# Cross-attention: scores in two row tiles of TensorE instead of one tall product

## The chip, the cores and the metric

The kernel runs on one core of a Trainium2 chip. The metric is the device time of one execution in microseconds. A core has TensorE (PE in the profile, its weight loads are PEld), VectorE (DVE), ScalarE (ACT), GpSimd (POOL) and SyncE (SP), which here only issues transfers. The engines run side by side, each takes its own instructions in the order in which they were written, and they wait for one another through semaphores. TensorE writes to eight banks of PSUM, 128 partitions by 512 floats each; the other engines read them and set them free.

## The reference, cut to what matters

Two layers are computed on a batch of 2 x 512 tokens of width 512. The first has causal self-attention with two experts, cross-attention, and a feed-forward of two experts; the second is a gated memory attention. The change lies in the first layer's cross-attention, and this is all of it:

```python
q = heads(x @ cq_w, 16, 16)                    # 2 x 512 tokens, 16 heads of width 16
k, v = split(encoder @ ckv_w, 2)               # 2 x 1024 keys, 16 heads of width 16
scores = einsum('bhqd,bhkd->bhqk', q / sqrt(16), k)
p = softmax(scores, axis=-1)
ctx = einsum('bhqk,bhkd->bhqd', p, v)
hidden = residual + ctx @ cdense_w
```

Arithmetic is float32. The kernel keeps the precision of a product of two float32 numbers by cutting each operand in a high and a low part and adding up high x high, high x low and low x high. For q and k these three stand one below the other in the contraction, 3 x 16 rows, so that one pass over TensorE does all three.

## The kernel before, in words

The stages follow each other: keys and values of the context, q, k and v of self-attention, self-attention, its output product, the queries of cross-attention, cross-attention, its output product, the feed-forward, the second layer. q, k and v of cross-attention go through scratch memory in HBM and come back as **stacks**: per unit a `q_cross` tile, a `k_cross` tile and a `v_cross` tile. A **unit** is a pair of heads of one batch entry, 16 in all (`UNITS`). Four slots hold stacks (`SLOTS`).

Softmax needs each row's maximum, and the probabilities are wanted with keys on the partitions, so the scores are computed twice.

- `scores` (L653): 128 queries x 512 keys, contraction 96 rows (48 of them zero), into one of four banks in turn (W0, W1, A1, H0). VectorE takes the maximum of each row (L1419, `half_max`).
- `max_parts`, `max_rows`: the maxima of a unit are cut in two parts, turned by four transposes (L661), copied by ScalarE to `stage_hi` (L1082) and sent by SP (L1913) as two more rows of the unit's `q_cross` stack.
- `probs` (L670): 128 keys x 512 queries, contraction 98 rows, the maximum subtracted in the same product, into one of three banks in turn (H1, H2, H3); below these are "turned scores". ScalarE takes the exponential into `probs` (L1096).
- `values` (L692): four products, v (with a column of ones for the denominator) against four blocks of probabilities, side by side in four groups of 32 columns of TensorE, into bank A0: a "quad". ScalarE copies the finished sum to `xs` (L1102).
- `turn_back` (L704): four transposes; VectorE adds the two halves of the keys (L1457, L1458), divides (L1461, L1463) and writes `cheads_out`.

The order of all this is one list of steps, `attention_steps(MT)`, which every engine walks on its own. A unit has eight steps. A step has two `scores` products and, 13 steps later in the list, two `probs` products; every second step has a quad. So 13 steps at the start have scores alone, 115 have both, 13 at the end have turned scores and quads alone. A product first waits until the reader of its bank has set it free (`claim`).

SP's queue is one for all: `store_rows`, then the stack of a later unit, seven transfers, and at `u == 2` also the first weights of the feed-forward, 2.3 MB.

Of the kernel before, what the change touches and what calls it, by code (L numbers as in the profile page):

```python
# [14 lines left out]
P = 128  # L15
# [4 lines left out]
NH = 16  # L20
# [11 lines left out]
SLOTS = {"self": 6, "cross": 4}  # L32
ONES = 96
FS = [384, 384, 384, 224]
# [32 lines left out]
def attention_steps(per_unit):  # L67

    rows_lag, values_lag = 2, 1
    lead = per_unit + 5
    n = UNITS * per_unit
    steps = []
    for x in range(lead + n + values_lag + 6):
        todo = []

        def at_end(what, since):

            u, r = divmod(since, per_unit)  # L80
            if since >= 0 and r == per_unit - 1 and u < UNITS:
                todo.append((what, u, 0))
# [3 lines left out]
        if x < n:  # L86
            todo.append(("scores", x // per_unit, x % per_unit))
        at_end("max_parts", x - 1)
        if 0 <= y < n:
            todo.append(("probs", y // per_unit, y % per_unit))  # L90
        if 0 <= v < n:
            todo.append(("values", v // per_unit, v % per_unit))
        at_end("max_rows", x - rows_lag)
        at_end("turn_back", v - 2)
        u, r = divmod(v - 4, per_unit)
        if v >= 4 and r == per_unit - 1 and u < UNITS and u % PAIRS == PAIRS - 1:
            todo.append(("context", u // PAIRS, 0))
        steps.append(todo)
# [3 lines left out]
def xattn_kernel(nc, x, ctx_in, pos, tt, ln_in_w, ln_attn_w, ln_cross_w, v_qkv, l_qkv, v_dense, l_dense,  # L102
# [41 lines left out]
    cq_scr = scratch("cq_scr", [2, C, B * L])  # L144
    ck_scr = scratch("ck_scr", [2, C, B * M])
# [3 lines left out]
    with ctx:  # L149
# [21 lines left out]
        hs = keep("hs", [P, T, H], F32)  # L171
        actT_hi = keep("actT_hi", [P, KH, B * L], F32R)
        actT_lo = keep("actT_lo", [P, KH, B * L], F32R)
# [4 lines left out]
        w_row = keep("w_row", [P, H], F32)  # L178
        rot = keep("rot", [P, TB, 3 * HD // 2], F32)
# [56 lines left out]
        for kind, n_k in (("self", L), ("cross", M)):  # L236
            size = (2 * L + 2 * n_k) * 4
            q_stacks[kind] = [sb_at(f"q_{kind}{s}", [P, 2, L], F32R, area_a + s * size) for s in range(SLOTS[kind])]
            k_stacks[kind] = [sb_at(f"k_{kind}{s}", [P, 2, n_k], F32R, area_a + s * size + 2 * L * 4) for s in range(SLOTS[kind])]
            v_stacks[kind] = [sb_at(f"v_{kind}{s}", [P, 512], F32, v_at[s]) for s in range(SLOTS[kind])]  # L240
        probs = sb_at("probs", [P, 4, 2, L], F32, area_b)
        heads_out = sb_at("heads_out", [P, TB, H], F32, area_c + 8 * KB)
# [1552 lines left out]
        def _(sp):  # L1795
# [103 lines left out]
            for u in range(2, TB):  # L1899
                load_stack("self", u)  # L1900
# [126 lines left out]
```

## Time and profile before

| | |
|---|---|
| median of 3 runs | 1096.85 us (1089.13 to 1097.65) |
| profiled execution, its own time | 1101.06 us |
| its span in the profile | 1099.1 us |
| PE busy | 989.2 us, 90% |
| DVE busy | 546.4 us, 50% |
| ACT busy | 423.4 us, 39% |
| POOL busy | 195.6 us, 18% |
| granted clock of TensorE over the span | 0.93 |

All times of instructions are of the one profiled execution. "Busy" of PE is the time in which at least one product is under way; a product of 512 columns takes 0.40 us from start to end but the next one starts 0.23 us after it, so a busy PE can still take more. The cross-attention stage runs from its first `scores` at 391.6 us to the last quad at 639.75 us. Of PEclk, 1.00 is 2.4 GHz and 0.50 is 1.2 GHz.

### The profile page before, as it was taken

To read this page: it belongs to the slowest core of one execution; us is meant where nothing else is said; L and a number is where in the kernel's file an instruction comes from. 1 tells how busy PE (TensorE), PEld (TensorE's weight loads), DVE (VectorE), ACT (ScalarE), POOL (GpSimd) and SP (SyncE) were. 2 spreads that over 40 slices of the span, in tenths; PEclk is the share of its full clock that TensorE was granted. 3 is DMA by queue.
4 is the path that set the end of the run, shared out by engine and by line. 5 is a ranking of instruction groups with operands and counts; after the bars stand their busy time and mean duration, and the time that the engine had idled before them with its cause. 6 is when DMAs were issued, how large, how long until landed. Compare 5 with 4: busy or idle time off the path is not lost. (4 is left out here: it accounts for less than half of the span.)

```text
span 1099.1 us, 14308 instructions
## 1 busy us (share of the span) xinstructions
PE 989.2 (90%) x5028; PEld 718.5 (65%) x5028; DVE 546.4 (50%) x1007; ACT 423.4 (39%) x836; POOL 195.6 (18%) x197
## 2 busy tenths in 40 slices
PE   6779986999999799799999988999999887889996
PEld 5657863555556655355555458999998775667775
DVE  4446543245543477778888543222223433445543
ACT  3542311344443216466766753221113222443331
POOL 2564420005147200500000011212113000000000
PEclk9889995599999969999999989999999998699998
DMA  9914666355400472634344040102020231010000
GB/s 329 365 48 153 201 179 158 97 128 143 107 21 1 84 118 35 156 54 62 54 61 55 1 173 1 51 1 86 1 86 23 95 138 42 0 39 11 20 20 29
DMA packets 86696, 94.17 MB, mean 86 GB/s; under 512 B 22600, under 2 KB 60564, under 8 KB 86612
## 3 DMA queue, kind: packets, MB, share of 16 engines
q1 hardware_dynamic: 86432, 92.95, 32.7%
q8 instruction: 51, 0.84, 0.3%
q14 instruction: 33, 0.27, 0.1%
q0 software_dynamic: 128, 0.10, 0.0%
q10 hardware_dynamic: 52, 0.01, 0.0%
HBM read 67.61 MB, written 25.17 MB: 84 GB/s over the span
## 5 line engine op out<-in xcount | busy, mean ns | idle before, releaser
L1096 ACT ACTIVATE probs<-pair 128x512 f32<-128x512 f32 (+3 forms) x384 | 182.9, 546 | 155.7 <-PE pair L673 94.4
L501 PE MATMUL pair<-ff_hi,actT_hi 128*128 128x384 f32 (+1 forms) x280 | 99.0, 353 | 7.7 <-PEq L833 7.7
L502 PE MATMUL pair<-ff_lo,actT_hi 128*128 128x384 f32 (+1 forms) x280 | 98.3, 351 | 0.0
L503 PE MATMUL pair<-ff_hi,actT_lo 128*128 128x384 f32 (+1 forms) x280 | 98.1, 350 | 0.0
L1138 ACT ACTIVATE silu_g<-pair 128x384 f32<-128x384 f32 (+1 forms) x40 | 18.3, 458 | 195.1 <-PE pair L503 195.1
L1514 DVE TENSOR_TENSOR hid<-pair,silu_g 128x384 f32<-128x384 f32 (+1 forms) x40 | 20.7, 516 | 146.5 <-ACT silu_g L1138 146.5
L670 PE MATMUL pair<-q_cross,k_cross 98*128 98x512 f32 x256 | 88.3, 426 | 4.4 <-DMA q_cross<-stage_hi 2.8
L1419 DVE TENSOR_REDUCE half_max<-work 128x1 f32<-128x512 f32 x128 | 83.9, 682 | 11.4 <-PE work L653 11.3
L692 PE MATMUL acc<-probs,v_cross 128*32 128x512 f32 x512 | 69.0, 608 | 5.9 <-ACT probs L1096 1.1
L670 PEld LDWEIGHTS pair<-q_cross,k_cross 98*128 98x128 f32 x256 | 49.2, 195 | 32.4 <-ACT probs L1096 17.5
L1689 POOL TENSOR_TENSOR ff_lo<-ff_raw,ff_hi 128x1536 fp32r<-128x1536 f32 (+3 forms) x13 | 38.4, 2957 | 146.1 <-ACT ff_hi L986 146.1
L501 PEld LDWEIGHTS pair<-ff_hi,actT_hi 128*128 128x128 f32 x280 | 54.5, 195 | 10.7 <-issue 8.9
L653 PE MATMUL work<-k_cross,q_cross 96*128 96x512 f32 x128 | 55.3, 456 | 1.3 <-DVE half_max L1419 1.2
L502 PEld LDWEIGHTS pair<-ff_lo,actT_hi 128*128 128x128 f32 x280 | 54.5, 195 | 2.0
L503 PEld LDWEIGHTS pair<-ff_hi,actT_lo 128*128 128x128 f32 x280 | 54.4, 194 | 0.8
L686 PE MATMUL acc<-probs,v_self 128*64 128x512 f32 (+3 forms) x256 | 54.7, 510 | 0.2 <-ACT xs L1102 0.2
L670 PE MATMUL pair<-q_self,k_self 98*128 98x256 f32 (+2 forms) x128 | 50.0, 449 | 4.9 <-DMA q_self<-stage_hi 4.8
L1419 DVE TENSOR_REDUCE half_max<-pair 128x1 f32<-128x512 f32 x64 | 43.7, 683 | 15.4 <-PE pair L653 15.4
L1412 DVE TENSOR_REDUCE row_max<-work 128x1 f32<-128x128 f32 (+2 forms) x64 | 30.7, 492 | 35.4 <-PE work L647 33.4
L501 PE MATMUL acc<-ff_hi,hidT_hi 128*128 128x512 f32 x110 | 46.3, 421 | 1.8 <-DVE hidT_lo L1534 1.3
L1694 POOL TENSOR_SCALAR sum_sq<-sum_sq 128x1 f32<-128x1 f32 x24 | 5.7, 239 | 231.7 <-ACT square_out L976 231.2
L1790 POOL TENSOR_SCALAR sum_sq<-sum_sq 128x1 f32<-128x1 f32 x8 | 1.5, 191 | 240.9 <-ACT square_out L1246 240.9
(337 smaller groups left out, 2256.4 us busy)
## 6 DMA issues: line engine op xcount, KB each, us to landing
q_self<-q_scr SPq DMA_DIRECT2D x48, 128.0 KB, 3.1
k_self<-k_scr SPq DMA_DIRECT2D x48, 128.0 KB, 3.2
k_cross<-ck_scr SPq DMA_DIRECT2D x48, 128.0 KB, 4.0
cv_scr<-cv_tile SPq DMA_DIRECT2D x8, 512.0 KB, 7.1
v_scr<-v_tile SPq DMA_DIRECT2D x8, 512.0 KB, 3.6
v_self<-v_scr SPq DMA_DIRECT2D x16, 256.0 KB, 4.0
v_cross<-cv_scr SPq DMA_DIRECT2D x16, 256.0 KB, 5.0
q_cross<-cq_scr SPq DMA_DIRECT2D x48, 64.0 KB, 3.4
```

The costliest lines, as they stand in the source:

```text
L501: pe.matmul(acc, s_hi, m_hi, start=first, stop=False)
L502: pe.matmul(acc, s_hi, m_lo, start=False, stop=False)
L503: return pe.matmul(acc, s_lo, m_hi, start=False, stop=last)
L653: mm = pe.matmul(acc[:, :], qs[0:ONES, j, i * P:(i + 1) * P], ks[0:ONES, j, h * L:(h + 1) * L], start=True, stop=True)
L670: mm = pe.matmul(acc[:, first:L], ks[0:ONES + 2, j, r * P:(r + 1) * P], qs[0:ONES + 2, j, first:L], start=True, stop=True)
L686: mm = pe.matmul(acc[j * 64:(j + 1) * 64, r * P:L], vs[:, (2 * r + j) * 64:(2 * r + j + 1) * 64], probs[:, n % 4, j, r * P:L], start=(r == ...
L692: mm = pe.matmul(acc[(2 * j + h) * 32:(2 * j + h + 1) * 32, :], vs[:, (2 * (r - 1 + h) + j) * 32:(2 * (r - 1 + h) + j + 1) * 32], probs[:, ...
L1096: free(act.activation(probs[:, n % 4, j, first:L], acc[:, first:L], ACT.Exp, scale=scale), (kind, "T", u, r, j))
L1412: free(dve.tensor_reduce(row_max[:, u % 2, i, j:j + 1], acc[:, 0:(i + 1) * P], AX, ALU.max, negate=True), product)
L1419: free(dve.tensor_reduce(dst, acc[:, :], AX, ALU.max, negate=True), product)
L1514: dve.tensor_tensor(hid[:, n % 2, 0:fw], src, silu_g[:, n % 2, 0:fw], ALU.mult).then_inc(hid_done, 1)
L1689: pool.tensor_tensor(lo, raw, hi.bitcast(F32), ALU.subtract).then_inc(weights_ready[s], 1)
```

## The change

The zero rows go. A stack's 48 rows stand twice in the 128 partitions, at 0 and at 64 (`GROUPS`): the first group holds keys 0 to 511, the second keys 512 to 1023, and the queries stand in both. Each product then uses 48 (turned scores: 50) rows in one half of TensorE's rows. There are as many products as before, of as many columns.

The steps are written anew. A step has one pair of `scores`, both halves of the keys of 128 queries, into two banks that are one tile (`pair0`, `pair1` in turn), and one pair of turned scores, both halves of a block of keys. TensorE issues them by group: score and turned score of group 0, then score and turned score of group 64. Turned scores, turned maxima and `turn_back` share three banks in turn (W0, W1, A1). VectorE takes one maximum over 1024 elements instead of two over 512. A quad comes every second step, three steps after its first turned scores, on 16 buffers of probabilities instead of 8. The halves of the keys are added by TensorE: `turn_back` multiplies by `add_halves`, 64 columns of float32, instead of an identity, and VectorE's two additions go. Six slots instead of four; a stack takes nine transfers, keys apart from queries. GpSimd writes ones into 12 blocks of 32 partitions instead of zeros into 16 and ones into 4.

```diff
-SLOTS = {"self": 6, "cross": 4}
+SLOTS = 6
+GROUPS = (0, 64)
+CROWS = 3 * CHD
+CSTEPS = 2 * TB
+def cross_attention_steps():
+    lead = CSTEPS + 5
+    n = UNITS * CSTEPS
+    steps = []
+    for x in range(n + lead + 4):
+        todo = []
+        y = x - lead
+        def at(what, since, arg=0):
+            u, r = divmod(since, CSTEPS)
+            if r == 0 and 0 <= u < UNITS:
+                todo.append((what, u, arg))
+        at("max_parts", x - CSTEPS)
+        if x < n:
+            todo.append(("scores", x // CSTEPS, x % CSTEPS))
+        if 0 <= y < n:
+            todo.append(("probs", y // CSTEPS, y % CSTEPS))
+        at("max_rows", x - CSTEPS - 1)
+        last = UNITS - 1
+        if y - 14 < CSTEPS * last:
+            at("turn_back", y - 14)
+        for c in range(TB):
+            at("values", y - 2 * c - 3, c)
```

On TensorE:

```diff
+            def turn_bank():
+                turns[0] += 1
+                return (W0, W1, A1)[turns[0] % 3]
+            def turned_scores(u, r, h):
...
+                acc = claim(pe, product, turn_bank())
+                mm = pe.matmul(acc[:, :], k_stacks["cross"][slot][g:g + CROWS + 2, j, c * P:(c + 1) * P],
+                               q_stacks["cross"][slot][g:g + CROWS + 2, j, :], start=True, stop=True)
...
+                        if what == "scores":
...
+                            pair = claim(pe, score, (PR0, PR1)[r % 2])
+                            probs_now = [t for t in todo if t[0] == "probs"]
+                            for h, g in enumerate(GROUPS):
+                                mm = pe.matmul(pair[:, h, :], qs[g:g + CROWS, j, i * P:(i + 1) * P], ks[g:g + CROWS, j, :],
+                                               start=True, stop=True)
...
+                                for _, u2, r2 in probs_now:
+                                    turned_scores(u2, r2, h)
...
+                        elif what == "max_rows":
+                            turn_rows("cross", u, turn_bank())
...
+                            acc = claim(pe, product, turn_bank())
                             for i in range(TB):
+                                mm = pe.matmul(acc[:, i * 64:(i + 1) * 64], pv_out[:, u % 2, i * P:(i + 1) * P],
+                                               add_halves[:, :, :].rearrange("p j d -> p (j d)"), start=True, stop=True)
```

On VectorE, GpSimd and SyncE (the last: keys, then queries of a unit):

```diff
+                            free(dve.tensor_reduce(row_max[:, u % 2, i, j:j + 1], acc[:, :, :].rearrange("p a b -> p (a b)"),
+                                                   AX, ALU.max, negate=True), product)
...
-                for r0 in (32, 64):
-                    link(pool.memset(raw32(q_stacks["cross"][s][r0:r0 + 32, :, :]), 0.0))
-                    link(pool.memset(raw32(k_stacks["cross"][s][r0:r0 + 32, :, :]), 0.0))
+                for g in GROUPS:
+                    pool.memset(raw32(k_stacks["cross"][slot][g + 32:g + 64, :, :]), 1.0).then_inc(stack_set, 1)
...
+                for h, g in enumerate(GROUPS):
+                    keys = heads[:, :, h * L:(h + 1) * L]
+                    sp.dma_start(raw32(ks[g:g + 2 * CHD, :, :]), keys).then_inc(stack_in[slot], 16)
+                    sp.dma_start(raw32(ks[g + 2 * CHD:g + CROWS, :, :]), keys[0:CHD, :, :]).then_inc(stack_in[slot], 16)
...
+                for g in GROUPS:
+                    sp.dma_start(raw32(qs[g:g + CHD, :, :]), heads[0:CHD, :, :]).then_inc(stack_in[slot], 16)
+                    sp.dma_start(raw32(qs[g + CHD:g + CROWS, :, :]), heads).then_inc(stack_in[slot], 16)
```

What that does to TensorE's queue, first in a stretch of two steps with nothing but products and a quad, from one quad to the next. Names carry the buffer's number. L653 before and L786 after are scores, L670 and L769 turned scores, L692 and L809 the quad (here its first row). Before:

```order
L653 MATMUL work1<-k_cross1_128,q_cross1_124 128x512 [waits bank_freed1]
L653 MATMUL acc1<-k_cross1_128,q_cross1_124 128x512 [waits bank_freed5]
L670 MATMUL pair0<-q_cross0_123,k_cross0_127 128x512 [waits bank_freed7]
L670 MATMUL pair1<-q_cross0_123,k_cross0_127 128x512 [waits bank_freed8]
L653 MATMUL pair0<-k_cross1_128,q_cross1_124 128x512 [waits bank_freed9,bank_freed6,bank_freed8,bank_freed4]
L653 MATMUL work0<-k_cross1_128,q_cross1_124 128x512 [waits bank_freed0]
L670 MATMUL pair1<-q_cross0_123,k_cross0_127 128x512 [waits bank_freed9]
L670 MATMUL pair0<-q_cross0_123,k_cross0_127 128x512 [waits bank_freed7]
L692 MATMUL acc0<-probs_135,v_cross0_131 32x512 [waits bank_freed8,bank_freed7]
```

After:

```order
L786 MATMUL pair1<-k_cross3_132,q_cross3_126 128x512 [waits bank_freed3]
L769 MATMUL acc1<-q_cross2_125,k_cross2_131 128x512 [waits bank_freed5]
L786 MATMUL pair1<-k_cross3_132,q_cross3_126 128x512
L769 MATMUL work0<-q_cross2_125,k_cross2_131 128x512 [waits bank_freed0]
L786 MATMUL pair0<-k_cross4_133,q_cross4_127 128x512 [waits bank_freed2,stack_in4]
L769 MATMUL work1<-q_cross2_125,k_cross2_131 128x512 [waits bank_freed1]
L786 MATMUL pair0<-k_cross4_133,q_cross4_127 128x512
L769 MATMUL acc1<-q_cross2_125,k_cross2_131 128x512 [waits bank_freed5]
L809 MATMUL acc0<-cprobs0_143,v_cross2_137 32x512 [waits bank_freed0,bank_freed5,bank_freed1,bank_freed4]
```

Ahead of the first turned score stood two scores, now one. The fourth turned score claims the bank of the first in both (`bank_freed7` before, `bank_freed5` after).

Second, the same stretch where a unit's maxima are turned (L661 before, L743 after). Before, up to the first turned scores:

```order
L661 MATMUL acc1<-ident_52,max_parts_67 4x128 [waits bank_freed5,parts_done]
L661 MATMUL acc1<-ident_52,max_parts_67 4x128 x3
L653 MATMUL pair0<-k_cross2_129,q_cross2_125 128x512 [waits bank_freed6]
L653 MATMUL work0<-k_cross2_129,q_cross2_125 128x512 [waits bank_freed0]
L670 MATMUL pair1<-q_cross0_123,k_cross0_127 128x512 [waits bank_freed9]
L670 MATMUL pair0<-q_cross0_123,k_cross0_127 128x512 [waits bank_freed7]
```

After, up to the quad:

```order
L786 MATMUL pair1<-k_cross4_133,q_cross4_127 128x512 [waits bank_freed3]
L769 MATMUL work0<-q_cross2_125,k_cross2_131 128x512 [waits bank_freed0]
L786 MATMUL pair1<-k_cross4_133,q_cross4_127 128x512
L769 MATMUL work1<-q_cross2_125,k_cross2_131 128x512 [waits bank_freed1]
L743 MATMUL acc1<-ident_52,max_parts_67 4x128 [waits bank_freed5,parts_done]
L743 MATMUL acc1<-ident_52,max_parts_67 4x128 x3
L786 MATMUL pair0<-k_cross4_133,q_cross4_127 128x512 [waits bank_freed2]
L769 MATMUL work0<-q_cross2_125,k_cross2_131 128x512 [waits bank_freed0]
L786 MATMUL pair0<-k_cross4_133,q_cross4_127 128x512
L769 MATMUL work1<-q_cross2_125,k_cross2_131 128x512 [waits bank_freed1]
L809 MATMUL acc0<-cprobs0_143,v_cross2_137 32x512 [waits bank_freed1,bank_freed5,bank_freed0]
```

The turned maxima stood between the quad and the scores, on banks that the scores use; now they stand behind the first step's products and take the third bank of the turned scores, so that the second step's two turned scores claim the banks of the first step's two. `turn_back` (L821 after) stands in the same place one period later.

## Rows read from the trace of the kernel before

**Rows 1.** Costliest groups, 400 to 720 us: line, engine, tiles, count; busy, mean ns; idle.
```profile
L692 PE MATMUL acc<-probs,v_cross 128*32 128x512 f32 x512 | 69.0, 608 | 5.9 <-ACT probs L1096 1.1
```

**Rows 2.** Time line, one period: start us, us, engine, line, count, idle before, releaser.
```profile
571.44 0.50 PE L653 MATMUL pair<-k_cross,q_cross 96*128 96x512 f32 x1
571.55 0.19 PEld L653 LDWEIGHTS work<-k_cross,q_cross 96*128 96x128 f32 x1
571.78 0.39 PE L653 MATMUL work<-k_cross,q_cross 96*128 96x512 f32 x1
...
572.01 0.64 PE L670 MATMUL pair<-q_cross,k_cross 98*128 98x512 f32 x2
...
572.51 2.07 ACT L1096 ACTIVATE probs<-pair 128x512 f32<-128x512 f32 x4 [1.23 <-PE pair L670]
...
572.95 0.71 PE L670 MATMUL pair<-q_cross,k_cross 98*128 98x512 f32 x2
...
573.16 0.19 PEld L670 LDWEIGHTS pair<-q_cross,k_cross 98*128 98x128 f32 x1 [0.25 <-ACT probs L1096]
...
573.74 1.07 PE L692 MATMUL acc<-probs,v_cross 128*32 128x512 f32 x8
```

**Rows 3.** Waits, 400 to 640 us: who waited for whom, us in total, times, longest.
```profile
PEld pair L670 <- ACT probs L1096: 17.5, 60, 0.9
```

**Rows 4.** Time line of TensorE, one unit of 13.89 us.
```profile
478.10 1.06 PE L692 MATMUL acc<-probs,v_cross 128*32 128x512 f32 x8
479.10 0.66 PE L704 MATMUL work<-ident,xs 128*128 128x128 f32 x4
479.51 0.48 PE L653 MATMUL acc<-k_cross,q_cross 96*128 96x512 f32 x1
...
482.79 0.60 PE L661 MATMUL acc<-ident,max_parts 128*4 128x128 f32 x4
483.14 0.48 PE L653 MATMUL pair<-k_cross,q_cross 96*128 96x512 f32 x1
...
491.99 1.06 PE L692 MATMUL acc<-probs,v_cross 128*32 128x512 f32 x8
```

**Rows 5.** Costliest groups, 800 to 1099 us: a maximum over 1024 elements.
```profile
L1608 DVE TENSOR_REDUCE row_max<-pair 128x1 f32<-128x1024 f32 x8 | 9.7, 1217 | 2.7 <-ACT attn L1237 2.7
```

**Rows 6.** Time line of VectorE, the first maxima of the stage.
```profile
393.13 0.68 DVE L1419 TENSOR_REDUCE half_max<-work 128x1 f32<-128x512 f32 x1
393.73 0.68 DVE L1419 TENSOR_REDUCE half_max<-acc 128x1 f32<-128x512 f32 x1
```

**Rows 7.** Time line, a stall behind a load of weights.
```profile
443.57 1.12 SPq L1959 DMA_DIRECT2D ff_raw<-in_L_xattn_l_down_dram  x1
...
453.36 0.75 PE L670 MATMUL pair<-q_cross,k_cross 98*128 98x512 f32 x2 [2.78 <-DMA q_cross<-stage_hi]
```

**Rows 8.** Time line of TensorE, the stage's end.
```profile
625.23 1.06 PE L692 MATMUL acc<-probs,v_cross 128*32 128x512 f32 x8
...
628.05 1.07 PE L692 MATMUL acc<-probs,v_cross 128*32 128x512 f32 x8
```

**Rows 9.** Windows: us, each engine's busy us and count, PEclk, DMA share, GB/s.
```profile
180.00:190.00 10.00, 10.00 (x35) 5.04 (x34) 1.96 (x4) 3.53 (x7) 0.00 (x0) 0.50 0.44 93
...
400.00:410.00 10.00, 9.12 (x22) 5.17 (x22) 9.59 (x19) 0.80 (x2) 0.00 (x0) 0.50 0.40 121
...
630.00:640.00 10.00, 8.11 (x44) 2.97 (x48) 1.10 (x4) 6.95 (x14) 0.00 (x0) 1.00 0.01 2
```

**Rows 10.** Time line of TensorE, self-attention: two units' turned maxima at either clock.
```profile
195.80 1.01 PE L661 MATMUL pair<-ident,max_parts 128*4 128x128 f32 x4
...
211.54 1.01 PE L661 MATMUL work<-ident,max_parts 128*4 128x128 f32 x4
...
260.06 0.60 PE L661 MATMUL pair<-ident,max_parts 128*4 128x128 f32 x4
...
268.72 0.60 PE L661 MATMUL work<-ident,max_parts 128*4 128x128 f32 x4
```

More of the change, by code:

```diff
@@ L78, in at_end @@
         def at_end(what, since):
[L80 to L81 removed]
+            u, r = divmod(since, TB)
+            if since >= 0 and r == TB - 1 and u < UNITS:
                 todo.append((what, u, 0))
@@ L375, in xattn_kernel @@
         rotated = sem("rotated")
-        stack_in = [sem(f"stack_in{i}") for i in range(SLOTS["self"])]
-        rows_in = [sem(f"rows_in{i}") for i in range(SLOTS["self"])]
+        stack_in = [sem(f"stack_in{i}") for i in range(SLOTS)]
+        rows_in = [sem(f"rows_in{i}") for i in range(SLOTS)]
         parts_done = sem("parts_done")
@@ L662, in attend @@
-                            fill_done(mm, product)
+                            turn_rows("self", u, work_bank())
                         elif what == "probs":
@@ L716, in _, with turn_rows @@
-            attend("self", self_steps, TB)
+                            turn_heads("self", u, heads_out, KH, work_bank)
+            def turn_rows(kind, u, place_):
+                pe.wait_ge(parts_done, u + 1 + (0 if kind == "self" else UNITS))
+                product = (kind, "max_rows", u)
+                acc = claim(pe, product, place_)
+                for i in range(TB):
+                    mm = pe.transpose(acc[0:4, i * P:(i + 1) * P], max_parts[:, u % 2, i, :].bitcast(F32), ident[:, :])
+                fill_done(mm, product)
@@ new lines, in turn_heads @@
+            def turn_heads(kind, b, src, nk, next_bank):
+                pe.wait_ge(heads_done, (b + 1) * PAIRS + (0 if kind == "self" else UNITS))
+                for i in range(TB):
+                    product = (kind, "ctxT", b, i)
+                    acc = claim(pe, product, next_bank())
+                    for k in range(nk):
+                        mm = pe.transpose(acc[:, k * P:(k + 1) * P], src[:, i, k * P:(k + 1) * P], ident[:, :])
+                    fill_done(mm, product)
+            turns = [0]
@@ new lines, in attend_cross @@
+            def attend_cross():
+                scale = 1.0 / np.sqrt(CHD)
+                for todo in cross_steps:
+                    for what, u, r in todo:
+                        if what == "max_rows":
+                            rows_of_maxima("cross", u)
+                        elif what == "probs":
+                            c = r // 2
+                            if u >= 1 and c < TB - 1:
+                                act.wait_ge(quads_done, (TB - 1) * (u - 1) + c + 1)
+                            elif u >= 1:
+                                wait_filled(act, ("cross", "PV", u - 1))
+                            for h in range(2):
+                                acc = wait_filled(act, ("cross", "T", u, r, h))
+                                free(act.activation(cross_prob(u, r, h), acc[:, :], ACT.Exp, scale=scale),
+                                     ("cross", "T", u, r, h))
+                        elif what == "values" and r == TB - 1:
+                            take_values("cross", u)
+                        elif what == "context":
+                            for i in range(TB):
+                                act_hi(("cross", "ctxT", u, i), u * TB + i, KC)
```

510 lines of the change are left out of this document (288 added, 222 removed).

## The prediction

> **What bounds the kernel now.** The page's first table says that TensorE is busy 90% of the span. I took the costliest groups next, then the time line of the cross-attention, since the change touches that stage alone, then the waits in it. The reader is to see that a busy TensorE is not a TensorE at its limit here.
>
> A quad is one group of four products, each written as two records (512 records for 256 products) [rows 1]. From one quad to the next the list has four scores and four turned scores. One such period is 3.30 us long and falls into four pieces [rows 2, 4]: quad to what follows it 1.00 (478.10 to 479.10); first score to the second 0.34 (571.44 to 571.78); second score to the first turned score 0.23; first turned score to the quad 1.73 (572.01 to 573.74). The last piece holds a loop over ScalarE. There are three banks for turned scores, so the fourth waits until the first one's exponential is done: the first starts at 572.01, its exponential at 572.51, the fourth's weights load at 573.16, after 0.25 us of waiting for ScalarE. That is 1.15 us from the first to the fourth's load and 0.58 from there to the quad. The fourth itself starts at 573.27, since it ends at 573.66 and a product is 0.39 long. The wait for ScalarE came 60 times in the stage [rows 3]. So TensorE's own work and this loop are nearly in balance: at 0.23 us per product it would have been 0.1 us earlier.
>
> Two of a unit's four periods are longer: one has `turn_back`, four transposes in 0.41 us, one the turned maxima, 0.35 us. A unit is 13.89 us (478.10 to 491.99) [rows 4], and 115 steps of eight, 14.4 units, run so.
>
> **The change part by part.** Write S for a score, T for a turned score, t = 0 at the first S behind a quad. Sums are against the profiled execution, 1101.06 us; the median of the runs is 1096.85, and I carry differences over to it.
>
> *Plain period.* One S stands ahead of the first T instead of two. T starts at 0.34, the fourth T still claims the bank of the first, so the quad starts at 0.34 + 1.73 = 2.07 and the period ends at 3.07 [rows 2]. Between first and fourth T stand five products. In pairs, one in each half of the rows, they take three times 0.23 and are hidden in the 1.15. One at a time they take six times 0.23, 1.40 from T to T against 1.26, and the period is 3.21. So the row tiles themselves decide 0.14 us here.
>
> *Period with the turned maxima.* They take the third bank, so the second step's T claim the banks of the first step's two. The fourth T now waits for the second exponential, 0.52 us behind the first (2.07 for four) [rows 2]: load at 0.34 + 1.15 + 0.52 = 2.01, quad at 2.59, end at 3.59. In pairs the products fit: second T at 0.57, drained 0.47 later (the time from the fourth T to the quad), transposes until 1.39, S, then T at 1.73 and 1.96. One at a time the second T is at 0.81, the fourth at 2.43, the end at 3.90. Before it was 3.62.
>
> *Period with `turn_back`.* Same claims, but four float32 products of 64 columns, two records each, stand where four transposes stood. No row has such a product. Bounds: 0.41 us, as the four transposes [rows 4], and 8 x 0.19 = 1.52, eight whole weight loads [rows 2]. I take twice the transposes, 0.84, since there are eight weight loads of 128 columns and the columns that stream are half as many. Second T 0.57, drain to 1.04, products to 1.88, S, T at 2.22 and 2.45, quad 2.92, end 3.92 (bounds: 3.59, where the claim takes over, and 4.60). One at a time: 4.39. Before: 3.69.
>
> *Unit.* 2 x 3.07 + 3.59 + 3.92 = 13.65, against 13.89: 14.4 x 0.24 = **-3.5 us**. The other engines have room: VectorE eight maxima of 1.22, 9.8 [rows 5], ScalarE 16 exponentials of 0.52, 8.3, each with some small work.
>
> *Start.* 13 steps of scores wait for VectorE, which took one maximum per 0.60 us [rows 6]. One of 1024 takes 1.22 against 0.68, so 0.60 + 0.54 = 1.14 for two: 13 x 0.06 = -0.8. With two buffers instead of four it may be nothing.
>
> *End.* 13 steps without scores: 2.82 per period, turned scores and quads alone [rows 8], unchanged by the same loop. Two `turn_back` of +0.42: +0.8.
>
> *Transfers.* Each unit moves 192 KB more (the queries, twice) and issues two more transfers on SP's queue, of at most the 1.12 us each that one of the weights took [rows 7]. That is hidden: the list of waits has none for a stack, and there are six slots instead of four. If the slots didn't cover it, TensorE would wait those 2 us in a unit. At unit 2 they delay the weights of the feed-forward, behind which the rows of maxima queue; T waited 2.78 us for them [rows 7]. Against that the rows get longer to arrive, since the `turn_back` period, which came ahead of the turned maxima, now falls between them and their first T. I take zero, between -1 and +1. GpSimd's fills end before the first score needs them.
>
> Sum: -3.5 - 0.8 + 0.8 = -3.5, 1093 us from the median. With `turn_back` at its bounds (14.4 x -0.33 and +0.68), nothing from the start, and the weights a microsecond either way: 1087 to 1105.
>
> **The rivals.**
>
> *One at a time* (the change doesn't do what it says). Two products in different halves don't run side by side, or the second of a group can't have its weights loaded while the first runs. Unit 2 x 3.21 + 3.90 + 4.39 = 14.71, 14.4 x 0.82 = +11.8: 1109. The second form has nearly that price: T then starts 0.40 behind S instead of 0.23, the whole of a product [rows 2], plain periods 3.13 and unit 14.6. It decides from the point where the five products outlast the 1.15 us. For it: each T stands directly behind an S of its own group. Against it: before, a weight load ran from 571.55 while the product before it, on the same rows, ran from 571.44 to 571.94 [rows 2]; and the quad's four products, side by side in columns, share one 1.00 us [rows 1, 2].
> The Trainium skill (TensorE: Matmul & The Clock Gate, Part 3: Packing small matmuls) says that a weight load overlaps a running product only when the row group differs, which speaks against this order. By that rule the time is this rival's; the trace disagrees for products of full height, and no row shows row tiles.
>
> *The clock.* With TensorE waiting more, its clock may stay at 1.2 GHz. The first 13 steps of the stage ran at 0.50, TensorE waiting for VectorE (the window 400 to 410 us) [rows 9]. In self-attention TensorE was busy throughout from 180 to 190 us and the clock still stood at 0.50; a unit took 15.74 us there (195.80 to 211.54) and 8.66 at 1.00 (260.06 to 268.72) [rows 10]. If some 40 us of the stage go like that, 40 x (1 - 8.66 / 15.74) = 18 us are lost: 1111; if all of it, far more. Against it: at the stage's end, with T and quads alone, the clock was 1.00 (630 to 640 us) [rows 9].
>
> *The loop doesn't bind.* If the fourth T does not in fact wait for the first one's exponential, as with exponentials that start earlier than 0.50 behind their T, products in pairs give a plain period of 0.34 + 3 x 0.23 + 0.47 + 1.00 = 2.50, with turned maxima 3.43, with `turn_back` 3.92: 12.35 per unit, -22 us: 1075. For it: the loop cost only 0.25 us a time so far. Against it: claim and three banks are as before in both lists.
> The Trainium skill (TensorEngine Tiling (Array Packing), Theoretical Speedup) gives up to twice the speed for a contraction of at most 64 rows; with that factor on 32 products of 0.23 per unit the estimate would be -53 us. No run here shows row tiles.
>
> **How the numbers follow.** Forecast 0.52, one at a time 0.20 (half of it in its second form), clock 0.12, loop not binding 0.16. The likeliest is 1093, its own range 1087 to 1105. To hold 8 in 10 the range takes in the rival at 1109 and part of the clock's, and goes down most of the way to 1075: 1080 to 1113. About 1%, 11 us, is what a measurement of this kernel tells from no change. Faster by over 1% (below 1086): the loop rival and a little of the forecast, 0.20. Slower by over 1% (above 1108): the clock, and most of the one-at-a-time case, 0.28. Within: 0.52.
>
> **What would show it.** Quads 3.07 apart in plain periods, and T's weight loads still waiting for ScalarE some 60 times, if the loop is right. Starts of S and T in pairs 0 to 0.05 us apart for the row tiles; 0.23 apart all along for the first rival. The length of `turn_back` directly. VectorE busy about 10 us a unit. A PEclk of 0.50 beyond the first 20 us of the stage would be the clock. I am wrong if plain periods are much below 3.07, or if a unit is above 14.2 at full clock.

## The result, and the profile after

The changed kernel takes 1081.84 us (median of 20 runs, 1068.68 to 1098.57) against 1092.91 us for the kernel before in the same sitting (20 runs). The ratio is 0.9863, 95% interval 0.9826 to 0.9901; a second sitting (1088.0 against 1090.33 us) gave 0.9924 (0.9872 to 0.9976). These ratios leave out the runs that are over 1.5% above the fastest of their kernel, the medians do not and give 0.990 and 0.998. So it is a little faster, by 0.2 to 1.4% depending on how one counts, where I had forecast -3.5 us, 0.3%. Its time lies inside the range of 1080 to 1113, but the forecast was "no change".

The profiled execution of the changed kernel took 1093.86 us (span 1092.1), 12 above the median, that of before 1101.06, 8 above. Here is one unit of TensorE's time line after the change, at full clock; it answers to [rows 2, 4]. L786 are scores, L769 turned scores, L809 the quad, L743 the turned maxima, L821 `turn_back`.

```profile
506.78 1.06 PE L809 MATMUL acc<-cprobs,v_cross 128*32 128x512 f32 x8
507.78 0.50 PE L786 MATMUL pair<-k_cross,q_cross 48*128 48x512 f32 x2
508.12 0.40 PE L769 MATMUL acc<-q_cross,k_cross 50*128 50x512 f32 x1
508.12 0.40 PE L769 MATMUL work<-q_cross,k_cross 50*128 50x512 f32 x1
508.35 0.40 PE L786 MATMUL pair<-k_cross,q_cross 48*128 48x512 f32 x2
508.59 0.40 PE L769 MATMUL work<-q_cross,k_cross 50*128 50x512 f32 x1
509.26 0.49 PE L769 MATMUL acc<-q_cross,k_cross 50*128 50x512 f32 x1 [0.27 <-ACT cprobs L1236]
509.68 1.06 PE L809 MATMUL acc<-cprobs,v_cross 128*32 128x512 f32 x8
510.68 0.50 PE L786 MATMUL pair<-k_cross,q_cross 48*128 48x512 f32 x2
511.01 0.41 PE L769 MATMUL work<-q_cross,k_cross 50*128 50x512 f32 x2
511.35 0.60 PE L743 MATMUL acc<-ident,max_parts 128*4 128x128 f32 x4
511.87 0.77 PE L786 MATMUL pair<-k_cross,q_cross 48*128 48x512 f32 x2
512.21 0.93 PE L769 MATMUL work<-q_cross,k_cross 50*128 50x512 f32 x2
513.07 1.07 PE L809 MATMUL acc<-cprobs,v_cross 128*32 128x512 f32 x8
514.07 0.51 PE L786 MATMUL pair<-k_cross,q_cross 48*128 48x512 f32 x2
514.41 0.40 PE L769 MATMUL acc<-q_cross,k_cross 50*128 50x512 f32 x1
514.41 0.40 PE L769 MATMUL work<-q_cross,k_cross 50*128 50x512 f32 x1
514.74 1.10 PE L821 MATMUL work<-add_halves,xs 128*128 128x64 f32 x8
515.78 0.51 PE L786 MATMUL pair<-k_cross,q_cross 48*128 48x512 f32 x2
...
516.46 1.07 PE L809 MATMUL acc<-cprobs,v_cross 128*32 128x512 f32 x8
...
519.37 1.06 PE L809 MATMUL acc<-cprobs,v_cross 128*32 128x512 f32 x8
```

Two scores now take the 0.50 us of one, and two turned scores start in the same hundredth (508.12 twice): the row tiles run side by side. A step of four products takes 0.57 us (507.78 to 508.35). The four periods, from quad to quad, are 2.90, 3.39 (turned maxima), 3.39 (`turn_back`) and 2.91; the unit is 12.59 us (506.78 to 519.37) against 13.89 [rows 4]. At 14.4 units that would be 18.7 us. A maximum of VectorE, the costliest group from 400 to 640 us (columns as in [rows 1]), takes what it took in [rows 5]:

```profile
L1588 DVE TENSOR_REDUCE row_max<-pair 128x1 f32<-128x1024 f32 x128 | 154.1, 1221 | 41.1 <-PE pair L786 38.4
```

The wait for ScalarE in the plain period is still there (0.27 us at 509.26, with TensorE empty before it). Over the stage the turned scores' loads met it 48 times (60 in [rows 3], same window and columns):

```profile
PEld work L769 <- ACT cprobs L1236: 15.7, 26, 1.0
PEld acc L769 <- ACT cprobs L1236: 12.3, 22, 0.9
```

Between the first score and the last quad the stage gained 11.1 us (391.64 to 639.75 before, 398.57 to 635.56 after), not 18.7. (That the stage began 6.9 us later in this execution can't be put down to the change: in the profiles of this kernel and its variants below, the first score came between 384.9 and 398.6 us.) Counted along the 64 quads from 0, each kernel from its own first score, the changed kernel was 0.9 us ahead at quad 0, 2.8 at quad 10, 0.1 at quad 15, 13.1 at quad 56 and 11.1 at the last. So it lost its lead once in the middle, and some of it at the end. It also gained less than it could in its first period, which took 4.69 us and not 2.90, since the clock was still at 0.50 for some 3 us of it. The middle is the stall of [rows 7], in the profile after:

```profile
449.01 0.51 SPq L2130 DMA_DIRECT2D ff_raw<-in_L_xattn_l_down_dram  x1
...
450.61 1.27 SPq L2083 DMA_DIRECT2D q_cross<-stage_hi  x2
...
458.37 0.79 PE L769 MATMUL work<-q_cross,k_cross 50*128 50x512 f32 x1 [4.84 <-DMA q_cross<-stage_hi]
```

The rows of the next unit's maxima were issued at 450.61, behind the feed-forward's weights, and TensorE stood for 4.84 us (2.78 before). SP's queue itself held the rows back for 2.0 us: ScalarE had copied the maxima by 448.63, and SP was busy from 443.48 to 450.57 with the nine transfers of a stack and the weights. Before, the rows were issued at 446.53, as soon as ScalarE was done (446.51). During the wait the clock fell. The windows, with the columns of [rows 9]:

```profile
440.00:460.00 20.00, 14.66 (x92) 6.23 (x84) 12.03 (x14) 10.82 (x22) 2.36 (x2) 0.91 0.63 185
460.00:480.00 20.00, 19.28 (x75) 7.29 (x75) 13.04 (x12) 8.93 (x17) 12.26 (x5) 0.50 0.22 55
480.00:600.00 120.00, 114.16 (x719) 48.34 (x718) 98.25 (x115) 89.70 (x174) 0.00 (x0) 1.00 0.26 64
...
620.00:640.00 20.00, 17.28 (x73) 6.20 (x74) 1.00 (x4) 9.47 (x18) 0.00 (x0) 0.66 0.06 11
```

From 460 to 480 us the granted clock was 0.50 (0.91 before in the same window), at the end 0.66 (1.00 before). From quad 10 to quad 15 the changed kernel took 29.55 us, where five periods at full clock are 15.5: 14.0 lost; before it was 26.90 against 17.2, 9.7 lost. But of these 9.7 only 4.4 belong to the late rows (two periods, 10.94 us in place of 6.58). The other 5.4 are a second wait of the kernel before, for VectorE, whose turned maxima ran beside GpSimd's cutting of the weights (a subtraction from 464.06 to 467.48):

```profile
464.24 3.26 DVE L1436 TENSOR_TENSOR max_parts<-row_max,max_parts 128x8 fp32r<-128x8 f32 x1
...
467.56 1.01 PE L661 MATMUL work<-ident,max_parts 128*4 128x128 f32 x4 [3.97 <-DVE max_parts L1436]
```

The changed kernel met this too (a cast of 2.42 us at 465.10), and TensorE waited 0.42 us for it. So the late rows and the slow clock behind them cost it nearly 10 us more than before. Before, the clock was back at 1.00 from 460 to 465 us; why it stayed at 0.50 for some 24 us here is open. Three periods near the end, quads 59 to 62, took 12.32 us against 8.88.

### The profile page after: what moved, and what is told of

Its sections match the earlier page's. It is cut to its first block and busy times, and to the rows that moved or that the text cites. A ratio compares the mean times of both kernels' runs of the same rounds, so it can differ in the third digit from the quotient of the medians.

```text
span 1092.1 us, 14286 instructions
## 1 busy us (share of the span) xinstructions
PE 969.0 (89%) x5092; PEld 684.3 (63%) x5092; DVE 529.9 (49%) x831; ACT 422.7 (39%) x836; POOL 177.6 (16%) x190
## 5 line engine op out<-in xcount | busy, mean ns | idle before, releaser
L1588 DVE TENSOR_REDUCE row_max<-pair 128x1 f32<-128x1024 f32 x128 | 154.1, 1221 | 41.1 <-PE pair L786 38.4
L1236 ACT ACTIVATE cprobs<-work 128x512 f32<-128x512 f32 x174 | 97.0, 594 | 41.5 <-PE work L769 41.0
L1214 ACT ACTIVATE probs<-pair 128x512 f32<-128x512 f32 (+3 forms) x128 | 50.1, 436 | 91.7 <-PE pair L709 91.5
L786 PE MATMUL pair<-k_cross,q_cross 48*128 48x512 f32 x256 | 73.4, 531 | 5.5 <-DVE row_max L1588 4.2
L809 PE MATMUL acc<-cprobs,v_cross 128*32 128x512 f32 x512 | 75.8, 669 | 0.0
L769 PE MATMUL work<-q_cross,k_cross 50*128 50x512 f32 x174 | 66.5, 457 | 10.0 <-ACT cprobs L1236 5.2
L786 PEld LDWEIGHTS pair<-k_cross,q_cross 48*128 48x128 f32 x256 | 30.1, 203 | 72.2 <-issue 35.9
L1236 ACT ACTIVATE cprobs<-acc 128x512 f32<-128x512 f32 x82 | 49.0, 597 | 27.3 <-PE acc L769 26.5
L769 PEld LDWEIGHTS work<-q_cross,k_cross 50*128 50x128 f32 x174 | 30.6, 204 | 26.7 <-ACT cprobs L1236 15.7
```

The lines of the kernel that those rows point to most:

```text
L769: mm = pe.matmul(acc[:, :], k_stacks["cross"][slot][g:g + CROWS + 2, j, c * P:(c + 1) * P], q_stacks["cross"][slot][g:g + CROWS + 2, j, :] ...
L786: mm = pe.matmul(pair[:, h, :], qs[g:g + CROWS, j, i * P:(i + 1) * P], ks[g:g + CROWS, j, :], start=True, stop=True)
L809: mm = pe.matmul(acc[(2 * j + h) * 32:(2 * j + h + 1) * 32, :], vs[:, block_no * 32:(block_no + 1) * 32], cross_prob(u, 2 * r + j, h), sta ...
L1214: free(act.activation(probs[:, n % 4, j, r * P:L], acc[:, r * P:L], ACT.Exp, scale=scale), ("self", "T", u, r, j))
L1236: free(act.activation(cross_prob(u, r, h), acc[:, :], ACT.Exp, scale=scale), ("cross", "T", u, r, h))
L1588: free(dve.tensor_reduce(row_max[:, u % 2, i, j:j + 1], acc[:, :, :].rearrange("p a b -> p (a b)"), AX, ALU.max, negate=True), product)
```

## The experiments

All were made from the changed kernel. A time alone says little here, since the runs of one kernel lie up to 30 us apart (1068.68 to 1098.57); the verdicts rest on the periods and the clock in the profiles.

**Rows full height, one product at a time** (`tall`).

```diff
-   k_stacks["cross"][slot][g:g + CROWS + 2, j, ...], q_stacks["cross"][slot][g:g + CROWS + 2, j, :]
+   k_stacks["cross"][slot][0:2 * CROWS + 2, j, ...], q_stacks["cross"][slot][0:2 * CROWS + 2, j, :]
-   qs[g:g + CROWS, j, ...], ks[g:g + CROWS, j, :]
+   qs[0:2 * CROWS, j, ...], ks[0:2 * CROWS, j, :]
```

> The changed kernel's order, but each score takes 96 rows and each turned score 98 rows from the top of the array, over both groups (so every score is a sum over both halves' keys; GpSimd also sets 12 blocks of the queries to zero at the stage's start). No two products can run side by side, as in the run that used one group, but the products are as tall as before the change. Theory A (one after the other they cost 0.23 us each at full clock, and the slow clock of the run with one group comes from its short products): clock 1.00 in the middle of the stage, plain period 3.06, with turned maxima 3.8, with turn_back 4.3, unit 14.2; against the changed kernel +24 us, against before about +5. Theory B (the order alone makes the gain, the slow clock made the loss): unit 13.1 or less at full clock. Theory C (the slow clock comes from the order, with TensorE kept from nothing): 0.50 throughout, about 1250 us.

Measured: 1092.81 us (10 runs), ratio to before 1.0046 (1.001 to 1.0083). A plain period on TensorE, and `turn_back` with the score behind it:

```profile
518.08 1.07 PE L809 MATMUL acc<-cprobs,v_cross 128*32 128x512 f32 x8
519.07 0.50 PE L786 MATMUL pair<-k_cross,q_cross 96*128 96x512 f32 x1
519.41 0.39 PE L769 MATMUL work<-q_cross,k_cross 98*128 98x512 f32 x1
...
519.88 0.40 PE L769 MATMUL acc<-q_cross,k_cross 98*128 98x512 f32 x1
520.11 0.40 PE L786 MATMUL pair<-k_cross,q_cross 96*128 96x512 f32 x1
...
521.14 1.06 PE L809 MATMUL acc<-cprobs,v_cross 128*32 128x512 f32 x8
...
529.75 1.00 PE L821 MATMUL work<-add_halves,xs 128*128 128x64 f32 x8
530.56 0.48 PE L786 MATMUL pair<-k_cross,q_cross 96*128 96x512 f32 x1
```

Products start 0.23 us apart (519.88 to 520.11), a step is 1.04 us (519.07 to 520.11), and the fourth turned score waits for nobody. Periods: 3.07, 3.05, 3.51, 3.97, a unit 13.60. The clock stood at 1.00 from 500 to 600 us. Theory A holds for the plain period (3.06 expected) and was 0.3 too high for the other two. This splits the change: all of it but the row tiles (the order, the merged maxima, the halves added by TensorE) brings 13.89 to 13.60, 0.29 a unit or 4 us; the row tiles bring 13.60 to 12.59, 1.01 a unit or 14.5 us. The products of full height that stand between pairs became longer by them: `turn_back` takes 0.81 us here (529.75 to 530.56) and 1.04 in the changed kernel (514.74 to 515.78), the turned maxima 0.35 (526.25 to 526.60) and 0.52 (511.35 to 511.87).

**One group of rows for both halves** (`one_group`).

```diff
-                g = GROUPS[h]
+                g = GROUPS[0]
-                            for h, g in enumerate(GROUPS):
+                            for h, g in enumerate((0, 0)):
```

> Both halves of the keys go through the first group of rows, so no two products can run side by side; the second half's scores and turned scores are computed from the first half's keys, all else is as in the changed kernel. Theory A (the gain is that the two halves start together, four products in the place of two): S and T then start 0.23 us apart one by one, a plain period is 1.00 + 0.34 + 6 x 0.23 + 0.34 = 3.06 us instead of 2.90, the one with turned maxima 3.8 instead of 3.39, the one with turn_back 4.3 instead of 3.39, a unit 14.2 instead of 12.59: 14.4 x 1.6 = 24 us over the changed kernel, about 1% slower than before. Theory B (the gain is the order, one score ahead of the first turned score instead of two, and the merged maxima; the halves matter little): a unit stays below 13.1 and the time within 7 us of the changed kernel.

Measured: 1258.77 us (4 runs), ratio 1.1584 (1.1512 to 1.1657). Neither theory had this. The first row is a window of this run, the next two are products in its time line:

```profile
500.00:600.00 100.00, 100.00 (x295) 47.27 (x293) 41.06 (x46) 42.34 (x71) 0.00 (x0) 0.50 0.19 43
```

```profile
607.27 0.62 PE L769 MATMUL acc<-q_cross,k_cross 50*128 50x512 f32 x1
607.70 0.62 PE L786 MATMUL pair<-k_cross,q_cross 48*128 48x512 f32 x1
```

And the same window of the run with products of 96 rows in the same order:

```profile
500.00:600.00 100.00, 99.60 (x558) 55.03 (x557) 75.84 (x91) 69.01 (x134) 0.00 (x0) 1.00 0.25 57
```

TensorE was busy (nearly) all the time in both, and the clock was 0.50 in the one, from 400 to 800 us throughout, and 1.00 in the other in this window. The two differ in the rows that a product uses (48 against 96). A unit took 25.7 us at that clock. What the pairs are worth at full clock this run cannot say; `tall` does.

**Order by kind** (`by_kind`): both scores, then both turned scores.

```diff
                                     fill_done(mm, score)
-                                for _, u2, r2 in probs_now:
-                                    turned_scores(u2, r2, h)
+                            for _, u2, r2 in probs_now:
+                                for h in range(2):
+                                    turned_scores(u2, r2, h)
```

> Two scores first and then two turned scores, instead of score and turned score of one group and then of the other. Theory A (each half of the rows takes its passes on its own; what stands in the queue between two passes of different halves does not hold them up): the pairs start together as now, S to T 0.34 us, unit 12.6, time equal to the changed kernel's. Theory B (it matters that passes of one group stand next to each other, since a weight load of the same group cannot go ahead otherwise): pairs start 0.1 to 0.2 us later, unit 13.0 or more, 6 us or more over the changed kernel.

Measured: 1082.85 us (10 runs), 0.9938 (0.9893 to 0.9983); periods 2.90, 2.90, 3.38, 3.39, a unit 12.57, as in the changed kernel. Theory A: it doesn't matter that passes of one group stand next to each other. The time line of the changed kernel shows why: both scores start at 507.78, though a turned score stands between them in the list and starts at 508.12. A pass for the other half goes ahead of one that waits for its own half.

**Half an exponential** (`half_exp`), **half a maximum** (`half_max`).

```diff
+                                n = L if u == 0 else L // 2
-   act.activation(cross_prob(u, r, h), acc[:, :], ACT.Exp, ...)
+   act.activation(cross_prob(u, r, h)[:, 0:n], acc[:, 0:n], ACT.Exp, ...)
```

```diff
-   dve.tensor_reduce(row_max[...], acc[:, :, :]...)
+   dve.tensor_reduce(row_max[...], acc[:, 0:1, :]...)
```

> From the second unit on ScalarE takes the exponential of the first 256 of 512 columns only (the rest of the probabilities is left as it was). Theory A (plain periods and those with the turned maxima are set by the loop over ScalarE): an exponential is about 0.25 us shorter, first T to fourth T's load falls from 1.14 to about 0.9 and in the period with the maxima, where two exponentials stand in the loop, by 0.5 or down to TensorE's own order; plain 2.6 instead of 2.90, with maxima 2.9 instead of 3.39, with turn_back 3.39 as before; unit 11.5 instead of 12.59. Theory B (VectorE, 8 maxima of 1.22 and some small work, about 10.6 of 12.6 us, holds the pace through the banks of the scores): unit above 12.2.

> VectorE takes the maximum of the first 512 keys only, 0.68 us instead of 1.22. Theory A (VectorE is covered but for the start): unit unchanged at 12.6; the 13 steps at the start, which wait for VectorE, shorten from 20.8 us to about 14. Theory B (VectorE holds the pace): unit below 12.2.

Half an exponential (1079.0 us, one run): plain periods 2.69, with maxima 2.96, with `turn_back` 3.38, a unit 11.72. The plain period's end:

```profile
507.91 0.40 PE L769 MATMUL acc<-q_cross,k_cross 50*128 50x512 f32 x1
...
508.84 0.49 PE L769 MATMUL acc<-q_cross,k_cross 50*128 50x512 f32 x1
509.26 1.06 PE L809 MATMUL acc<-cprobs,v_cross 128*32 128x512 f32 x8
```

First to fourth turned score is 0.93 us instead of 1.14: the loop over ScalarE sets the plain period and the one with the maxima, and not the one with `turn_back`. Half a maximum (1072.04 us, one run) left the unit at 12.59 and brought the first quad from 20.78 to 16.66 us after the first score: VectorE, 0.69 instead of 1.22 us a time, matters at the start alone (I had expected 14).

**Weights earlier** (`ff_early`), **and cut in small pieces** (`ff_early_small`).

```diff
             for u in range(UNITS):
                 store_rows("cross", u)
+                if u == 2:
...
+                    load_ff(0)
...
                 if 1 <= u < UNITS - SLOTS + 1:
                     load_cross_keys(u + SLOTS - 1)
                     load_cross_queries(u + SLOTS - 1)
-                if u == 2:
...
-                    load_ff(0)
```

```diff
-                split(hi, lo, raw, weights_ready[0])
+                for c in range(0, hi.shape[1], 256):
+                    part = slice(c, c + 256)
+                    link(pool.tensor_copy(hi[:, part], raw[:, part]))
...
```

> SyncE issues the first weights of the feed-forward ahead of the stack of unit 7 instead of behind it, right behind the rows of unit 2: some 9 us earlier, so that they land before the rows of unit 3. Theory A (the changed kernel gives back what the rows queued behind the weights and the slow clock after it cost): no wait of 5 us for the rows, no 0.50 from 460 to 480 us; quads 10 to 15 take 17 to 20 us instead of 29.5, the time falls by 10 to 12 us against the changed kernel. Theory B (GpSimd's cutting of these weights, which slows VectorE's turned maxima down, brings the slow clock by itself): the wait goes, the slow stretch stays, -4 to -6 us. Theory C (the 2.3 MB only delay something else, the rows of unit 2 or the stack of unit 7): no change.

> As the run that issues the weights earlier, and GpSimd cuts them in pieces of 256 columns, six pieces in the place of one. Theory A (what was left there was VectorE's cast of the maxima, 0.17 us by itself and 3.15 us beside one of GpSimd's subtractions of 3.46 us; TensorE then waited 2 us for it and ran at 0.50 for some 9 us): the cast takes under 0.8 us, the wait and the slow stretch go, quads 10 to 15 take 16 us instead of 21.8, the time falls by about 5 us more. Theory B (the slow stretch has another cause, or the smaller pieces hinder VectorE more often): quads 10 to 15 take 20 us or more.

Weights earlier: 1073.27 us (6 runs), 0.986 (0.9794 to 0.9926), which the times alone don't tell from the changed kernel's 0.9863 and 0.9924. The wait for the rows is gone, the slow clock is not, as in theory B; quads 10 to 15 took 21.8 us. VectorE, GpSimd and TensorE there:

```profile
456.06 3.15 DVE L1539 CAST max_parts<-row_max 128x8 fp32r<-128x8 f32 x1
```

```profile
455.72 3.46 POOL L1822 TENSOR_TENSOR ff_lo<-ff_raw,ff_hi 128x1536 fp32r<-128x1536 f32 x1
```

```profile
459.46 0.60 PE L743 MATMUL acc<-ident,max_parts 128*4 128x128 f32 x4 [1.59 <-DVE max_parts L1540]
```

The cast of eight numbers per partition ends with GpSimd's subtraction, at 459.2; it takes 0.17 us elsewhere. TensorE waits for it, and runs at 0.50 from 460 to 470 us. The Trainium skill (SBUF — State Buffer, Who interferes with whom) says that a cast in VectorE's two-port mode and GpSimd shut each other out for a whole instruction; the 3.15 us agree, though no row shows the mode of this cast.

In small pieces: 1066.38 us (6 runs), 0.9812 (0.9749 to 0.9875). The longest such cast is 0.75 us, and the clock stays:

```profile
449.35 0.75 DVE L1539 CAST max_parts<-row_max 128x8 fp32r<-128x8 f32 x1
```

```profile
440.00:460.00 20.00, 18.94 (x125) 8.01 (x124) 16.41 (x19) 14.40 (x28) 17.82 (x33) 1.00 0.43 83
460.00:480.00 20.00, 19.18 (x123) 8.02 (x119) 16.08 (x20) 14.84 (x30) 0.15 (x1) 1.00 0.43 107
```

Quads 10 to 15 took 15.8 us, against 15.5 for five periods at full clock. In the same sitting the changed kernel had 0.9924 (1088.0 us): the stall and what followed it cost it 1 to 2%, as much as it gained over before or more.

**Quads cut in two** (`half_quads`), **with the weights earlier** (`half_quads_ff`), **and the copy moved up** (`best`).

```diff
-            at("values", y - 2 * c - 3, c)
+            at("values", y - 2 * c - 3, (c, 0))
+            at("values", y - 2 * c - 4, (c, 1))
...
-   acc[(2 * j + h) * 32:(2 * j + h + 1) * 32, :], ..., cross_prob(u, 2 * r + j, h)
+   acc[(2 * j + h) * 32:(2 * j + h + 1) * 32, cols], ..., cross_prob(u, 2 * r + j, h)[:, cols]
```

The copy (`best`), in ScalarE's loop over the two exponentials of a step:

```diff
                                 free(act.activation(cross_prob(u, r, h), ...), ("cross", "T", u, r, h))
+                                for what2, u2, r2 in todo:
+                                    if h == 0 and what2 == "values" and r2 == (TB - 1, 1):
+                                        take_values("cross", u2)
```

> A quad is cut in two by queries: columns 0 to 255 where it stood, columns 256 to 511 one step later, so that half a quad stands between any two pairs of turned scores. Theory A (the wait for the exponential is what a plain period has left, and half a quad takes half of 1.00 us): a step is 0.34 + 0.33 + 0.50 = 1.17, a unit 8 x 1.17 + 0.52 + 1.04 = 10.9, held at 10.9 or a little above by VectorE (8 x 1.22 and 0.8 of small work); 14.4 x 1.6 = 23 us less than the changed kernel. Theory B (twice as many weight loads of 32 columns, 0.11 each, four in a row, don't hide behind products of 256 columns; half a quad 0.70): unit 12.5, no change. Theory C (switching between scores and quads costs each time, as the 0.34 us from first score to next product): a step 1.4, unit 12.8, slightly slower.

> Both: the weights issued earlier and the quads cut in two. Theory A: the two gains add up, -10 and -23, 1050 us or a little above, if the clock stays at 1.00. Theory B: with waits gone the gains overlap, or the clock falls to 0.50 in some stretch; not below 1065.

> As the run with both (weights earlier, quads cut in two), and ScalarE copies a unit's finished sum between the two exponentials of that step instead of behind them. In that run the first half quad of the next unit waited 0.53 us for the copy in every unit. Theory A: that wait goes or nearly, 14.4 x 0.5 = 7 us less, 1054 us where that run took 1061. Theory B (the second exponential, 0.6 us later, keeps a turned score waiting for its bank instead): no change.

A step of `half_quads_ff`, and the start of the next unit (half quad, scores, turned scores, half quad):

```profile
508.10 0.64 PE L812 MATMUL acc<-cprobs,v_cross 128*32 128x256 f32 x8
508.67 0.50 PE L787 MATMUL pair<-k_cross,q_cross 48*128 48x512 f32 x2
509.01 0.40 PE L770 MATMUL work<-q_cross,k_cross 50*128 50x512 f32 x2
509.33 0.64 PE L812 MATMUL acc<-cprobs,v_cross 128*32 128x256 f32 x8
...
512.36 0.64 PE L812 MATMUL acc<-cprobs,v_cross 128*32 128x256 f32 x8 [0.48 <-ACT xs L1199]
```

Half a quad takes 0.57, a step 1.24, the wait for ScalarE is gone but for one of 0.5 us a unit, for the copy of the finished sum. A unit is 12.15, not 10.9: I had left that wait out, and had the step at 1.17 and `turn_back`'s step at 2.2 instead of 2.40. By itself the cut gave nothing: 1080.42 us (10 runs), 0.9944 (0.9906 to 0.9982), since the stall was still there and TensorE ran at 0.50 from 450 to 480 us after it. With the weights earlier it has the lowest ratio of all: **1061.18 us** (6 runs), 0.9746 (0.9697 to 0.9794), with the clock at 1.00 from 420 to 600 us; the intervals of `ff_early_small` and `best` overlap it. That VectorE's cast took only 0.95 us there is luck: it fell beside a cast of GpSimd (449.99 to 451.46), not beside a subtraction. The copy moved up took the wait of 0.5 us down to 0.1 and gave 0.3 back in the step with the maxima: a unit 12.03, 1063.31 us (6 runs, another sitting), 0.9785 (0.9722 to 0.9848), no measurable difference, as in theory B.

The changed kernel as it is, beside the last two runs (`after_again`):

> The changed kernel once more, beside the next two on one chip, so that what they add to it can be read directly. Ratio to before as measured: 0.983 to 0.990.

Measured: 1088.0 us (12 runs), 0.9924 (0.9872 to 0.9976), just above what was expected; 12.58 a unit, and quads 10 to 15 in 30.5 us: the stall and the slow clock are there again.

## Why the prediction was wrong, point by point

**The reading of before** held: the loop over ScalarE, with three banks, is what a plain period waits for (`half_exp`), and VectorE is covered (`half_max`).

**Plain period**: forecast 3.07, measured 2.90. First turned score to the fourth's weight load was 1.14, as forecast (1.15). What was off is the piece behind it, load to quad: 0.58 forecast, 0.42 measured (509.26 to 509.68). The 0.58 of [rows 2] held 0.11 from the load to the fourth's start, behind a product that was still running; with pairs, TensorE is empty there, and the remaining 0.47 is 0.42.

**Turned maxima**: forecast 3.59, measured 3.39. The claim works as said, the fourth's load waits for the second exponential; again load to quad is 0.43 instead of 0.58.

**`turn_back`**: forecast 3.92, measured 3.39. The products themselves were taken too low, 1.04 against 0.84, and well inside the bounds; at 0.84 I had them as they are behind products of full height (0.81 in `tall`), and left out what the change from pairs and back adds. But **here the step failed that prices a pair**: "second T at 0.57, drained 0.47 later". I let score and turned score follow each other in each half, with the halves shifted by one place, three places of 0.23 in a step, and a drain behind. In fact both scores start together and both turned scores 0.34 behind them, and the next operation 0.33 behind those: 0.67 instead of 1.04, twice in this period. The drain of 0.47 was that of a fourth product alone. How far off this was shows in `tall`: my unit "in pairs", 13.65, is what one product at a time takes, 13.60. The tiles decide 1.01 us a unit: 0.58 in the `turn_back` period, which no claim holds up, and 0.12 to 0.17 in each of the others, where the loop hides the rest (I had 0.14 for a plain one).

The Trainium skill (TensorE: Matmul & The Clock Gate, Part 3: Packing small matmuls) says that TensorE pulls weight loads for another row group ahead of products in flight. The trace agrees: the second score's weights load at 507.78, those of the turned score listed ahead of it at 507.89. It shows more than that, since the second score itself starts ahead of that turned score (507.78, 508.12) and the order counts for nothing (12.57 in `by_kind`, 12.59 here). The two places follow from this and not from the loads alone.

**Start**: forecast -0.8, measured -0.9 (21.66 to 20.78 us from the first score to the first quad), most of it at 0.50 in both. **End**: forecast +0.8, measured +1.9 from quad 56 to the last (23.0 us against 21.06), with a slow clock that before did not have; at full clock the same stretch takes 18.6 us (`ff_early`), -2.4, so the sign of the forecast was wrong and the clock hid it. **Transfers**: forecast 0, between -1 and +1; the stall lengthened from 2.78 to 4.84 us, and between quads 10 and 15 the changed kernel lost 4.3 us more than before, which had a second wait there. That I called the rows better off is the second mistake: SP's queue held them for 2.0 us, and I left out that the clock can fall with a stall.

**The rivals.** One at a time: refuted by the time line. Its second form, that a weight load of the same group can't hide, is also refuted: with one group, products 0.62 long start 0.43 apart at half the clock, and at full height 0.23 apart. The clock: not as I priced it, 18 us or more, but with the stall ahead of it, at the start and at the end, 8 us were given back. The loop that doesn't bind: its size was nearly right (12.35 against 12.59 a unit) and its reason wrong; the loop binds in three of four periods, as in the forecast.

So the sign and the mechanisms of the order were right, the unit's gain was five times too small (-0.24 against -1.30), and what I had put beside the sum, a late transfer and the clock, gave back part of it. In the profiles, 14 units from quad 0 to quad 56 at -1.30 are -18.2, the start -0.9; the first period gave back 1.8, quads 10 to 15 4.3, the end 1.9: -11.1 in all. That 1081.84 us lies in the range is luck, two mistakes of opposite sign. Why the slow clock comes at the end of the stage was not settled: it came in both profiles of the changed kernel and in `by_kind`, not in `half_max` or `half_quads`, which had the stall in the middle too, and not where that stall was gone.

## What to carry to other kernels

When products share an array by rows, count the places in time from a pair's start to the next operation, not each product by its old spacing, and ask which period has no other wait: the gain shows there alone. Two more transfers a unit and a faster stage met the same large load later in the queue (the rows were held back 2.0 us here), so look up which rows queue behind such a load, and what the clock does after the wait. A wait of 4.84 us cost 14.0 in all, with the slow clock behind it; removing that and the wait for one small cast was worth at least as much as the whole change.

## What the runs showed of the hardware

- TensorE busy 99.9% of 400 us at a granted clock of 0.50, with products of 48 and 50 rows one after the other (and quads of 128 rows between them); the same order with 96 and 98 rows ran at 1.00. Pairs of 48 rows side by side ran at 1.00 from 480 to 600 us.
- Two scores in different halves of the rows start together (507.78), ahead of a turned score that stands between them in the list (508.12).
- Four float32 products of 64 columns took 1.04 us between pairs of row tiles at full clock, 1.89 at half (474.29 to 476.18), and 0.81 between products of full height (`tall`).
- Half a quad (256 columns, with all its weight loads) takes 0.57 us where a whole one takes 1.00.
